# Feed-forward net of a transformer block: the first product from two precomputed parts, chunks in turn, logarithm in halves

**Profiler page.** The page is one execution under the profiler, slowest core; times in us unless marked ns, Lnnn a source line. Parts: engine busy times, 40 slices in busy tenths (PEclk is TensorE's granted clock), DMA queues, the critical chain, the costliest instruction groups (busy, mean ns, idle before and its releaser), DMA issues.

```text
span 2225.7 us, 29970 instructions; the slowest of 8 cores (2201.2 to 2225.7 us)
## 1 busy us (share of the span) xinstructions
PE 2025.3 (91%) x9268; PEld 880.5 (40%) x9268; DVE 1210.6 (54%) x1515; ACT 1493.9 (67%) x1776; POOL 30.2 (1%) x38
## 2 busy tenths in 40 slices
PE   3799899999999999879977998999999999999997
PEld 1334334443433444334433443344333434444443
DVE  5645787787776422231236568767766763224224
ACT  3377788899999744434432797898999995444443
POOL 1000000000000000000000000000000000000000
PEclk9878899999999999999998999999999999999998
DMA  8200011011005200331152100000000060004003
GB/s 211 49 9 11 0 20 35 23 39 39 20 1 108 45 29 1 95 95 38 39 132 67 29 11 1 10 10 2 10 10 1 1 133 29 1 1 145 8 1 123
DMA packets 21748, 90.70 MB, mean 41 GB/s; under 512 B 2656, under 2 KB 2912, under 8 KB 20064
## 3 DMA queue, kind: packets, MB, share of 16 engines
q1 hardware_dynamic: 17280, 65.07, 9.7%
q0 software_dynamic: 4320, 23.73, 6.7%
HBM read 95.73 MB, written 16.78 MB: 51 GB/s over the span
## 4 chain that ended last, share of the span: by engine, by line
PE 79%; DVE 8%; issue 5%; ACT 5%; DMA 2%; DVEq 0%; ACTq 0%; SPq 0%
PE ps_s L466 19%; PE ps_pv L483 18%; PE ps_w L531 15%; PE ps_w L450 8%; PE ps_w L544 7%; PE ps_s L584 4%; PE ps_w L436 3%; ACT pt L655 3%; PE ps_w L556 2%; DMA lx<-x 1%; PE ps_w L500 1%; DVE stg L813 1%; DVE yt L933 1%; PE ps_s L424 1%; DVE stg L811 1%
## 5 line engine op out<-in xcount | busy, mean ns | idle before, releaser
L655 ACT ACTIVATE pt<-ps_s 128x1024 bf16<-128x1024 f32 x1024 | 1020.5, 1023 | 180.3 <-PE ps_s L466 162.1
L466 PE MATMUL ps_s<-qe,ke 128*128 128x512 bf16 x2048 | 623.3, 386 | 53.5 <-ACT pt L655 45.7
L483 PE MATMUL ps_pv<-pt,V 128*128 128x512 bf16 x2048 | 626.3, 386 | 20.5 <-DVE stg L811 14.1
L819 DVE RECIPROCAL rec<-stg 64x256 f32<-64x256 f32 x256 | 424.6, 1709 | 2.3
L450 PE MATMUL ps_w<-xn,wqk 128*128 128x512 bf16 x1024 | 325.4, 388 | 6.4 <-DVE V L789 5.9
L466 PEld LDWEIGHTS ps_s<-qe,ke 128*128 128x128 bf16 x2048 | 184.9, 99 | 347.5 <-issue 203.6
L483 PEld LDWEIGHTS ps_pv<-pt,V 128*128 128x128 bf16 x2048 | 201.9, 99 | 286.3 <-issue 73.8
L679 ACT ACTIVATE h<-ps_w,sm 128x512 bf16<-128x512 f32 x144 | 99.1, 688 | 121.0 <-PE ps_w L544 98.6
L436 PE MATMUL ps_w<-wvt,xn 128*128 128x512 bf16 x512 | 150.0, 402 | 10.2 <-DVE V L789 10.2
L857 DVE TENSOR_SCALAR cb<-tz,cB,cA 128x512 bf16<-128x512 f32 x16 | 8.7, 547 | 272.4 <-ACT tz L686 272.4
L450 PEld LDWEIGHTS ps_w<-xn,wqk 128*128 128x128 bf16 x1024 | 101.6, 100 | 135.9 <-issue 33.4
(11 more groups left out here) (123 smaller groups left out, 1568.2 us busy)
## 6 DMA issues: line engine op xcount, KB each, us to landing
ut<-x SPq DMA_DIRECT2D x32, 512.0 KB, 4.3
xt<-x SPq DMA_DIRECT2D x32, 512.0 KB, 5.0
out<-yt SPq DMA_DIRECT2D x32, 512.0 KB, 3.7
lx<-x SPq DMA_DIRECT2D x16, 512.0 KB, 7.8
wqk<-wqk POOLq DMA_DIRECT2D x16, 512.0 KB, 6.1
wvt<-wv POOLq DMA_DIRECT2D x4, 1024.0 KB, 10.5
w1t<-cnw POOLq DMA_DIRECT2D x2, 2048.0 KB, 20.3
gw<-gcw SPq DMA_DIRECT2D x2, 2048.0 KB, 22.1
```

What stands on the lines that cost most here:

```text
L466: mm = pe.matmul(ps_s[blk % 2][:, m * 512:(m + 1) * 512], ke[j % 2][hh][:, blk * 128:(blk + 1) * 128], qe[j % 2][hh][:, q0:q0 + 512], star ...
L483: mm = pe.matmul(ps_pv[m][:], V[j // 4][:, at_v:at_v + 128], pt[(n - 1) % 3][:, m * 512:(m + 1) * 512], start=(blk == 0), stop=(blk == TB ...
L655: act.activation(pt[(n - 1) % 3][:], ps_s[blk % 2][:], AF.Exp, bias=-8.0, scale=0.125).then_inc(sem["exp_done"], 1)
L819: v.reciprocal(rec[lo:lo + 64, r * 256:(r + 1) * 256], stg[hi:hi + 64, r * 256:(r + 1) * 256]).then_inc(sem["rcp_done"], 1)
```

**Old kernel.**

- median of 3 runs: 2227.99 us (2212.6 to 2247.51)
- the profiled execution's own time: 2227.25 us
- its span on the slowest core (core 7): 2225.7 us
- spans of all cores: 2201.2 to 2225.7 us
- granted TensorE clock, cores 0 to 5 / cores 6, 7: 0.971 to 0.976 / 0.961
- PE busy: 2025.3 us, 91%
- ACT busy: 1493.9 us, 67%
- DVE busy: 1210.6 us, 54%
- chain that ended last: PE 79%, DVE 8%, issue 5%, ACT 5%, DMA 2%

**Computes.**

```python
def _twist(x):
    o_r, o_i, p_r, p_i = jnp.split(x, 4, axis=-1)
    return jnp.concatenate([p_r, -p_i, -o_r, o_i], axis=-1)
def ffn(x):                                   # x: [B, 2048, 1024], normalised
    gf = _global_net(x.mean(axis=1, keepdims=True), ...)
    out = x
    for _ in range(3):
        h = _gelu(out @ w1 + b1)              # 1024 -> 1024
        h = _gelu(h @ w2 + b2)                # -> 512
        h = _gelu(h @ w3 + b3)                # -> 256
        tf = _sigmoid(h @ w4 + b4)            # -> 1
        coupling = 0.1 + adaptive_range * (0.7 * gf + 0.3 * tf - 0.5) * 2.0
        out = out + coupling * _twist(out)
    return out
xn = _layernorm(x)
return x + attention(xn) + ffn(xn)            # in attention q and k go through softplus = ln(1 + exp)
```

**Patch.** The combination of x and its twist stays linear: after each cycle `out` is a x + b twist(x) with a and b for each token. So x w1 (`u`) and twist(x) w1 (`vv`; the twist is taken by permuting the weight's blocks, the negative ones from a copy `nw1`) are made once for a chunk, copied to SBUF by ScalarE, and VectorE combines them for the second and third cycle (`mix`), from which ScalarE makes the Gelu. The first cycle takes its Gelu from `u` in PSUM. The chunks go in turn, one at a time; `vv`, the next chunk's `u` and the output projection of the chunk before are laid between the stages of a cycle as fills. `final` is two stages, `fin1` (scaling and twist) and `fin2` (adding the projection), with two buffers in place of three; each `lnorm` is issued some stages ahead of its transpose, with one load buffer. `ln1p` is done in halves of 512, each two stages later in the list of fills.

```diff
@@ order_of_work
         got.append(("qexp", s, j, w, ch))
+        got.append(("ln1p", s, j, w, ch))
         if ch % 2:
-            got += [("ln1p", s, j, w, ch // 2), ("rope", s, j, w, ch // 2)]
+            got.append(("rope", s, j, w, ch // 2))
...
+                if fills[k][0] == "ln1p":
+                    tail = [fills.pop(k)]
+                    if k < len(fills) and fills[k][0] == "rope":
+                        tail.append(fills.pop(k))
+                    k = min(k + 2, len(fills))
+                    fills[k:k] = tail
...
-        seq = [(0, 0), (1, 0), (0, 1), (1, 1), (0, 2), (1, 2), (2, 0), (3, 0), (2, 1), (3, 1), (2, 2), (3, 2)]
...
+        def norm(tb):
+            if s == 0:
+                o.add("lnorm", 1, tb)
+                if tb + 1 < TB:
+                    o.add("ldu", tb + 1, 1, bank="u0")
+        def norm_out(tb):
+            if s == 0:
+                o.add("lntr", 1, tb, bank=f"s{tb % 2}")
...
+        for ob in range(CK):
+            unit("u", 0, ob)
...
+        for q in range(NCH):
+            pool = [vu("vv", 0) + vu("u", 1) + vu("vv", 1, 0, 4), vu("vv", 1, 4) + vu("u", 2) + vu("vv", 2, 0, 2),
+                    vu("vv", 2, 2) + vu("u", 3), vu("vv", 3)][q]
...
+            a0, b0, c0, m0 = take(2), take(2), take(1), take(4)
+            if q == 0:
+                e0, a1, b1, c1, m1, e1, a2, b2 = take(2), take(1), take(1), take(1), take(4), take(2), [], []
+            elif q < 3:
+                e0, a1, b1, c1, m1, e1, a2, b2 = wo(b), wo(b + 1)[:1], wo(b + 1)[1:], take(1), take(4), wo(b + 2), wo(b + 3)[:1], wo(b + 3)[1:]
...
+            for it in range(3):
+                fa, fb, fc, fm, fe = phases[it]
+                for ob in range(4):
+                    o.add("f2", s, q, it, ob, bank=o.wbank())
...
+                fill(fa)
+                flush()
+                o.add("f3", s, q, it, 0, bank=o.wbank())
+                fill(fb)
+                if it:
+                    norm_out(4 * q + 2 * it - 2)
+                    norm(4 * q + 2 * it - 1)
+                o.add("f3", s, q, it, 1, bank=o.wbank())
...
+                fill(fc)
+                flush(q == 3)
+                if it < 2:
+                    o.add("f4b", s, q, it, bank="pv0")
+                o.add("f4t", s, q, it, bank="pv1")
+                if it < 2:
+                    for g in range(4):
+                        fill(fm[g + 1:g + 2] if it and g else fm[0:2] if it else fm[g:g + 1])
+                        o.add("mix", s, q, it + 1, g)
+                    fill(fe)
+                    if it:
+                        norm_out(4 * q + 1)
+                    flush()
+                    norm(4 * q + 2 * it)
+                else:
+                    norm_out(4 * q + 3)
+                    flush(q == 3)
+        for tb in range(14 if s else 12, TB):
+            fill(wo(tb))
+            flush()
@@ pe_program
+                    t = k if kind == "u" else (k + 4) % CK
+                    if kind == "vv" and 2 <= t < 6:
+                        lhs = nw1[:, (t - 2) * DM + ob * 128:(t - 2) * DM + (ob + 1) * 128]
+                    else:
+                        lhs = w1t[:, t * DM + ob * 128:t * DM + (ob + 1) * 128]
+                    mm = pe.matmul(pw(bank)[:], lhs, xn[:, k * S + q * QT:k * S + (q + 1) * QT], start=(k == 0), stop=(k == CK - 1))
...
+                    if ob == 0 and it and k in (0, 4, 6):
+                        pe.wait_ge(sem["mixg_done"], 2 * nth("mix", s, q, it, max(1, k // 2)))
@@ act_program
-                act.activation(mag[n % 2][:], etmp[:], AF.Ln, bias=1.0, scale=1.0).then_inc(sem["ln1p_done"], 1)
+                act.activation(mag[half % 2][:, ch % 2 * 512:ch % 2 * 512 + 512], etmp[:, ch % 2 * 512:ch % 2 * 512 + 512], AF.Ln, bias=1.0, scale=1.0).then_inc(sem["ln1p_done"], 1)
...
+            elif kind == "u":
+                act.activation(h1[q % 2][:, ob * QT:(ob + 1) * QT], pw(bank)[:], AF.Gelu, bias=sm[:, C_B1 + ob:C_B1 + ob + 1], scale=1.0)
+                act.copy(ut_[q % 2][:, ob * QT:(ob + 1) * QT], pw(bank)[:]).then_inc(sem[f"{bank}_free"], 1)
+            elif kind == "vv":
+                act.copy(vt_[q % 2][:, ob * QT:(ob + 1) * QT], pw(bank)[:]).then_inc(sem[f"{bank}_free"], 1)
+            elif kind == "mix":
+                act.wait_ge(sem["mix_done"], n)
+                src = mx[g % 2][:] if it == 1 else ut_[q % 2][:, g * 2 * QT:(g + 1) * 2 * QT]
+                for e in range(2):
+                    ob = 2 * g + e
+                    act.activation(h1[q % 2][:, ob * QT:(ob + 1) * QT], src[:, e * QT:(e + 1) * QT], AF.Gelu,
+                                   bias=sm[:, C_B1 + ob:C_B1 + ob + 1], scale=1.0).then_inc(sem["mixg_done"], 1)
@@ dve_program
+                if it == 1:
...
+                    v.tensor_mul(m2, v2, c_).then_inc(sem["mix_step"], 1)
+                    v.wait_ge(sem["mix_step"], mix_steps[key])
+                    v.tensor_add(m2, u2, m2).then_inc(sem["mix_done"], 1)
+                else:
...
+                    v.tensor_mul(u2, u2, a_)
+                    v.tensor_mul(v2, v2, b_).then_inc(sem["mix_step"], 1)
+                    v.wait_ge(sem["mix_step"], mix_steps[key])
+                    v.tensor_add(u2, u2, v2).then_inc(sem["mix_done"], 1)
```

More of the change, by code:

```diff
@@ L99, in attention @@
                         fills += v_unit(s, 1, 4 * j + u // 2)
+            k = 0
+            while k < len(fills):
+                if fills[k][0] == "ln1p":
[4 more added lines that the diff above has]
+                    fills[k:k] = tail
+                    k += len(tail)
+                else:
+                    k += 1
             side = {}
@@ L256, in norms @@
[L256 to L264, removed]
@@ L266, in order_of_work @@
-        if s == 0:
[L267 to L287, removed]
+        for b in range(2):
+            o.add("ldx", s, b, bank=f"x{b}")
@@ new lines, in order_of_work, with unit, flush @@
+        if s == 0:
+            o.add("ldu", 0, 1, bank="u0")
+        o.add("negw", s)
+        def unit(kind, q, ob):
+            o.add(kind, s, q, ob, bank=o.wbank())
+        due, ready = [], [0, 1]
+        def flush(first=True):
+            while due and ("fin1", s, due[0]) in o.index:
+                tb = due.pop(0)
+                o.add("fin2", s, tb)
+                o.add("store", s, tb)
+                if 1 <= tb < TB - 1:
+                    ready.append(tb + 1)
+            for tb in list(ready):
+                if first and ("f4t", s, tb // 4, 2) in o.index:
+                    ready.remove(tb)
+                    o.add("fin1", s, tb)
+                    if tb + 2 < TB:
+                        o.add("ldx", s, tb + 2, bank=f"x{tb % 2}")
@@ new lines, in fill @@
+        def fill(units):
+            for kind, *key in units:
+                if kind == "wo":
+                    tb, h = key
+                    while h == 0 and tb - 2 in due:
+                        flush()
+                    o.add("wo", s, tb, h, bank=f"s{tb % 2}" if h == 0 else None)
+                    if h:
+                        due.append(tb)
+                else:
+                    unit(kind, *key)
+        def norm(tb):
[3 more added lines that the diff above has]
+                    o.add("ldu", tb + 1, 1, bank="u0")
@@ new lines, in norm_out, with wo, vu, take @@
+        def norm_out(tb):
+            if s == 0:
+                o.add("lntr", 1, tb, bank=f"s{tb % 2}")
+        def wo(tb):
+            return [("wo", tb, 0), ("wo", tb, 1)]
+        def vu(kind, q, lo=0, hi=CK):
+            return [(kind, q, ob) for ob in range(lo, hi)]
+        for ob in range(CK):
+            unit("u", 0, ob)
+            if ob == 4:
+                o.add("gca", s)
+        for q in range(NCH):
+            pool = [vu("vv", 0) + vu("u", 1) + vu("vv", 1, 0, 4), vu("vv", 1, 4) + vu("u", 2) + vu("vv", 2, 0, 2),
+                    vu("vv", 2, 2) + vu("u", 3), vu("vv", 3)][q]
+            def take(n):
+                got, pool[:] = pool[:n], pool[n:]
+                return got
+            b = 4 * q - 4
+            a0, b0, c0, m0 = take(2), take(2), take(1), take(4)
[3 more added lines that the diff above has]
+                e0, a1, b1, c1, m1, e1, a2, b2 = wo(b), wo(b + 1)[:1], wo(b + 1)[1:], take(1), take(4), wo(b + 2), wo(b + 3)[:1], wo(b + 3)[1:]
+            elif s:
+                e0, a1, b1, c1, m1, e1, a2, b2 = wo(b), wo(b + 1)[:1], wo(b + 1)[1:], [], wo(b + 2) + wo(b + 3), wo(b + 4), wo(b + 5)[:1], wo(b + 5)[1:]
+            else:
+                e0, a1, b1, c1, m1, e1, a2, b2 = wo(b), wo(b + 1)[:1], wo(b + 1)[1:], [], wo(b + 2), [], wo(b + 3)[:1], wo(b + 3)[1:]
+            phases = ((a0, b0, c0, m0, e0), (a1, b1, c1, m1, e1), (a2, b2, take(len(pool)), [], []))
+            for it in range(3):
+                fa, fb, fc, fm, fe = phases[it]
+                for ob in range(4):
+                    o.add("f2", s, q, it, ob, bank=o.wbank())
+                if q == 0 and it == 0:
```

(148 more changed lines are left out.)

89 lines of the change are left out of this document (30 added, 59 removed).

**Forecast.** TensorE was taken to set the time in the feed-forward part. The terms summed as 2228 - 106 - 25 + 32 + 15 + 5 + 5 = 2154 us; the prediction was 2152 us, range 2105 to 2195.

**Effect.** The changed kernel takes 2111.22 us (median of 4 runs; the fastest 2100.22), the kernel before, run beside it, 2220.3 us. That is 109 us less, more than the 76 us forecast, and inside the range of 2105 to 2195 us.

The account below looks back on a forecast made before the run.

Parts of the forecast that it names:

- The matmuls: Feed-forward first product: 512 of 1536 matmuls go, at 208 ns each, 106 us less.
- New holes at the cycle changes: Feed-forward part, 16 cycle changes: a chain on ScalarE, which also empties PSUM, costs 2 us each, 32 us more.
- the two-buffer end: End of the kernel: two output buffers in place of three lengthen it by about 5 us.
- Waiting for normalised tiles: First sequence's feed-forward part: normalisations issued well before their transposes win back about 25 of 32.7 us.
- The clock: Feed-forward part: clock lost behind the new holes, as the first sequence shows, 15 us more.
- The logarithm in halves: ScalarE: splitting costs 163 ns, 64 times, 10 us, about half of it felt, 5 us more.
- The strongest way to the other side: Cycle changes: ScalarE's queue holds both banks full, holes of 7 us or more, ending near 2280 us; slower given 0.04.

**Why the prediction was right, and where its terms were off.**

The main cause of the measured outcome is the one forecast: TensorE sets the time in the feed-forward part, and 512 of 1536 matmuls of the first product went. With these matmuls put back and everything else of the change kept, the feed-forward parts grew by 91 us, of the 121 us by which a core with a granted clock near 0.975 became faster (2201.5 to 2080.5 us). That 2111.22 us lies inside the range of 2105 to 2195 us was close, and in part luck: the sum of the terms was 47 us too long on such a core, and two of its terms had the wrong sign.

- **The matmuls, forecast -106 us.** Right. Busy time in the second feed-forward part, where the granted clock hardly moved (0.98 and 0.97), fell by 51.7 us, so about 103 us for both. The 208 ns of the forecast is a mean that takes in matmuls of one column; 512-wide ones start 0.216 us apart, which would make 110 us. Doubling the twist's matmuls gave back 91 us rather than 106 us, since the longer fills cover some 13 us of holes.
- **New holes at the cycle changes, 32 us, and the two-buffer end, 5 us.** The mechanism is as the trace shows it, the size of the first too small. TensorE's waits for ScalarE's Gelus and copies grew by 26.8 us in the first feed-forward part and by 17.6 us in the second (all such waits added up), 44 us in place of 32. The largest of them, 8.0 us in the first sequence's last chunk, leads back to VectorE: the coefficient of the next cycle began 6.2 us after its tanh was ready, because a normalisation ahead of it on VectorE waited 13.28 us for its load. The forecast counted nothing for that, and no run gave the load its second buffer back. The wait at the end grew from 8.3 to 15.1 us in the second sequence, as forecast, but fell from 8.3 to 0.9 us in the first. With 2.6 us that the transposes now wait, all this is 46 us against 37 us. The causes are read from the waits; no run took ScalarE's copies away.
- **Waiting for normalised tiles, forecast -25 us.** All 35.8 us went (32.7 us in the stretch that the forecast read). Moving only the normalisation ahead of the output's add, in the old kernel, took 28.3 us off by itself: the seven of ten waits behind that add went. The other three, of 4.6 to 4.7 us, stood behind the update of the activations between two cycles, which the changed kernel no longer has.
- **The clock, forecast +15 us.** The sign was wrong, and this is the largest miss. The forecast took the clock of 0.92 in the first feed-forward part as the price of any holes, and charged it to the new ones. It belonged to the old holes, which went: busy time there fell by 15 us more than in the second part, for the same matmuls removed, and with the matmuls put back into the changed kernel the same 1756 took 343.83 us of busy time in place of 359.19 us. The new holes are mostly shorter. The old ones were about 3.6 us each, and after one of 3.17 us eight matmuls took 2.83 us; after a new one of 2.22 us they went on at full pace:

```profile
1849.07 3.18 PE L620 MATMUL ps_w<-h1A,w2t 128*128 128x512 bf16 x14 [2.22 <-ACT vb L760]
```

  The length alone does not settle it: seven of the ten old holes, of 3.2 to 4.7 us, were followed by eight transposes in 1.01 us, which is half pace, and three, of 2.5, 3.2 and 4.6 us, by eight in 0.61 us, which is full pace. A stretch of 200 us in the middle of the changed part (core 3), with 15 us of idle time and no hole above 2.1 us, shows a granted clock of 1.00:

```profile
830.00:1030.00 200.00, 184.94 (x963) 84.11 (x962) 85.02 (x185) 126.47 (x208) 1.58 (x3) 1.00 0.25 76
```

  Of the new holes the few long ones do cost clock: the 20 us around the last chunk's, of some 8 us (1050 to 1070 us, the same core), have 0.68. Half pace, 0.43 us from one 512-wide matmul to the next, is the level of 1.2 GHz (512 columns in 0.43 us), and 0.216 us that of 2.4 GHz. The Trainium skill, in "TensorE: Matmul & The Clock Gate", Part 1, says that "the default state is throttled, and activity releases the throttle"; the trace agrees, with half pace behind the hole of 3.17 us and full pace again after the eight transposes and five matmuls of the first product.
- **The logarithm in halves, forecast +5 us.** The sign was wrong. The step that failed was to price it by ScalarE's own time. That did grow: 128 of 635 ns in place of 64 of 1057 ns is 13.6 us. The forecast had also taken the exps' times for the logarithm's, 163 ns for a split. But ScalarE's total was not what limited attention; the wait behind it was. An exp and a whole logarithm in a row (593 + 1057 ns) held up the next exp of scores, and TensorE with it, 57 times, 49.1 us in all. With the logarithm alone changed in the old kernel these waits fell to 11.8 us and attention got 16 us shorter; with halves but no shift, 40.6 us and 4 us. A shift without halves was not run. In the changed kernel attention is 12.9 us shorter.

  The Trainium skill, in "ScalarE: Activation LUTs", under "What ACT_TABLE_LOAD costs", gives 186 ns + 0.833 ns per element for an activation with immediate operands. By it two halves cost, as an estimate, 186 ns more than a whole; the trace has 2 x 635 - 1057 = 213 ns.

In sum: -103 (matmuls) - 36 (waits) - 15 (clock) + 46 (holes and end) - 13 (attention) = -121 us on cores with a granted clock near 0.975, where the forecast had -106 - 25 + 15 + 37 + 5 = -74 us. The 47 us between them are mostly the clock (30 us) and the logarithm (18 us), both charged as costs and both gains.

The strongest way to the other side, ScalarE's queue holding both banks full at every cycle change with 7 us or more each, did not come: the one hole of that length in the first feed-forward part, 8.0 us, leads back to VectorE's wait for a load.

**What to carry to other kernels.**

Where one engine is saturated, count the instructions that leave it at their spacing at full clock; that term held here (103 us of busy time against 106), and what the rest of the order costs has to be read from the waits of that stage. Before charging a clock loss to new holes, look at how long the old ones are and what they cost: waits of about 3 us, caused by a short operation queued on another engine behind one that waits, cost 1.37 us for each microsecond of waiting, while new holes of about 2 us or less left the granted clock at 1.00. Issuing such an operation early has its own price where its input may be late: here a normalisation that waited for its load held up the coefficient behind it by some 6 us, and TensorE stood for 8.0 us. And price a split or a shift on a helper engine by the longest run of work that it puts ahead of what the busy engine needs next, not by the helper's total time.

**What the runs showed of the hardware that was not expected.**

- After a hole of 3.17 us in an otherwise dense stretch, TensorE ran eight transposes at half pace, issued five matmuls at 0.43 us and then went on at 0.216 us; after a hole of 2.22 us it went on at full pace at once. It also did so after three of the ten old holes, one of them of 4.6 us.
- On otherwise equal work, a core's time comes in steps: in one run of the kernel before, the six cores with a mean clock of 0.971 to 0.976 took 2201 to 2210 us and the two with 0.961 took 2222 and 2226 us. The step is of about the size of the logarithm's whole effect, so the slowest core's time alone could not resolve that effect, and one core's stages could. In that run the step arises in one stretch: cores 6 and 7 reached the first feed-forward part at 773 us, the others at 753 to 758 us, and the later stages differ by 5 us at most. From 120 to 220 us both had a granted clock of 0.81 with TensorE hardly ever idle, and on core 7 the weight loads were 0.262 us apart, in place of 0.216 us, while cores 4 and 5 of the same die had 1.00. What brings this on, no run shows. On core 7:

```profile
160.00:180.00 20.00, 20.00 (x77) 8.16 (x76) 12.66 (x12) 15.67 (x17) 0.00 (x0) 0.81 0.00 1
```
